# Dummy rows of the experts' regions written during the second attention instead of pads behind the counts

### What is the reference?

```
x = x + attn(ln(x))                                # first attention
q = ln(x) @ Wq.T + bq ; k, v = ctx @ Wk.T + bk, ctx @ Wv.T + bv
x = x + softmax(causal(q @ k.T / 8)) @ v @ Wo.T + bo     # second attention, 8 batches x 16 heads
h = ln(x)
probs = softmax(h @ router_w + router_b)           # 16 experts
topw, topi = top_k(probs, 4); topw /= sum(topw)
for each expert e:                                 # w1: 256 x 512, w2: 512 x 256
    x += (gelu(h @ w1[e] + b1[e]) @ w2[e] + b2[e]) * gate[:, e]
```

### What does the change do?

Every row of every region is written as a dummy row during the attention: three fills of 512 rows in each pair from n = 2 on, part by part over the 16 experts, 9 parts in all. The source is built at the start of the stage in room that the weights of experts 4 and 5 take later; it holds four kinds of dummy row numbers (experts 0, 1, 2, and all others). A batch's scatters wait for the fills of its part. The 32 pad transfers, their source, the position that VectorE computed for them and the wait on them go. Beside that, some steps of the plan move: `add_b2` and `store_x2` at p = 0 and `add_b2` at p = 7 go behind the scores of the last block, the transposition of x at p = 6 is split, and four buffers of rows and w1 are in use from tile 25 on instead of 23.

```diff
+PAD_STEP, PAD_KINDS = PAY - D, 4
+FILLS = -(-REGION // S)
+FILLS_A_PAIR = 3
...
-            middle += {..., 6: [("place", done)]}.get(p, [])
-            second += {..., 7: [("add_b2", (done, 0))]}.get(p, [])
+            middle += {..., 6: [("place", done)], 7: [("add_b2", (done, 0))] if coming < B else []}.get(p, [])
+            second += {1: [("output", (done, 1, 1))], 3: [("transpose_x3", (done, 1))]}.get(p, [])
...
         if done >= 1 and p == 0:
-            first += [("add_b2", (done - 1, 1)), ("store_x2", done - 1)]
+            middle += [("add_b2", (done - 1, 1)), ("store_x2", done - 1)]
...
-                       6: [("transpose_x", (coming, c)) for c in range(KC)]}.get(p, [])
+                       6: [(step, (coming, 1)) for step in ("transpose_x", "lower_x")]}.get(p, [])
+            ahead_of_max += [("transpose_x", (coming, 0))] if p == 6 else []
+            middle += [("lower_x", (coming, 0))] if p == 6 else []
...
+        finish += [("add_b2", (done, 0))] if n == B * PAIRS - 1 else []
...
-        plan += [*high_w2(*other), ("scores", (n, 1)), ("soften", (n, 1)), *low_w2(*other), *middle, ("even", (n, 1)), *second, *finish, *scatters]
+        second += [("fill", divmod(i, E)) for i in range(FILLS_A_PAIR * (n - 2), FILLS_A_PAIR * (n - 1)) if 0 <= i < FILLS * E]
+        plan += [*high_w2(*other), ("scores", (n, 1)), *ahead_of_max, ("soften", (n, 1)), *low_w2(*other), *middle, ("even", (n, 1)), *second, *finish, *scatters]
...
-        plan += {11: [("count_tiles", None), ("pad_rows", None)], ...
-        plan += [("pad", e_) for e_ in (2 * (j - 12), 2 * (j - 12) + 1) if 0 <= e_ < E]
+        plan += {11: [("count_tiles", None)], ...
...
+            elif step == "fill":
+                part, e_ = at
+                w.wait_ge(pad_set, "id")
+                w.wait_ge(filled[part % 2], (part - 2, E - 1, RT - 1) if part >= 2 else None, part >= 2)
+                first, last = e_ * REGION + part * S, e_ * REGION + min((part + 1) * S, REGION)
+                rows = rows_dram[first:last, :].rearrange("(n p a) c -> p n a c", p=P, a=RT)
+                for a in range(RT):
+                    start = (min(e_, PAD_KINDS - 1) * RT + a) * PAD_STEP
+                    sp.dma_start(rows[:, :, a, :], pads[:, start:start + PAY].rearrange("p (n c) -> p n c", n=1).broadcast_to(
+                        [P, (last - first) // ROWS, PAY])).then_inc(filled[part % 2].of((part, e_, a)), 16)
...
             elif step == "scatter":
                 b, part, n, blk = at
                 w.wait_ge(s_norm, (n, blk))
+                w.wait_ge(filled[b % 2], (b, E - 1, RT - 1))
...
-FEW, MORE, MORE_AT = 2, 4, 23
+FEW, MORE, MORE_AT = 2, 4, 25
...
             # load_x of the experts
-                w.wait_ge(padded, (E - 1, RT - 1), j >= SURE_TILES)
+                w.wait_ge(gone["filled"][(FILLS - 1) % 2], (FILLS - 1, E - 1, RT - 1))
...
-            elif step == "pad":
-                w.wait_ge(pad_at, 0)
-                w.wait_ge(pad_set, "id")
-                row = sp.value_load(pad_i[0:1, j:j + 1], min_val=0, max_val=E * REGION - ROWS)
-                for a in range(RT):
-                    sp.dma_start(rows_dram[bass.ds(row, ROWS), :].rearrange("(p a) c -> p a c", p=P)[:, a, :],
-                                 pads[:, a * PAD_STEP:a * PAD_STEP + PAY]).then_inc(padded.of((j, a)), 16)
...
-    out = nc.dram_tensor("out", (TOKENS + ROWS, D), F32, kind="ExternalOutput").ap()
+    out = nc.dram_tensor("out", (TOKENS + PAD_KINDS * ROWS, D), F32, kind="ExternalOutput").ap()
```

More of the change, by code:

```diff
@@ L39 @@
 PAY = D + 1 + E
-PAD_STEP = PAY - D
+PAD_STEP, PAD_KINDS = PAY - D, 4
+FILLS = -(-REGION // S)
 GATE_AT = (0, 32, 64)
@@ L111, in __init__ @@
         self.bqT, self.bkT, self.bvT = (sb(name, [P, PAIRS]) for name in ("bqT", "bkT", "bvT"))
-        self.spare, self.b2s = sb("spare", [P, PAY + (RT - 1) * PAD_STEP]), sb("b2s", [P, D], F32R)
-        self.bo = self.spare[:, 0:D]
+        self.bo, self.b2s = sb("bo", [P, PAY + (RT - 1) * PAD_STEP])[:, 0:D], sb("b2s", [P, D], F32R)
         self.rw, self.rb = sb("rw", [P, KC, E]), sb("rb", [P, E])
@@ L962, in attention_plan @@
             break
-        gap, first, middle, second = [], [], [], []
+        gap, first, ahead_of_max, middle, second = [], [], [], [], []
         if b >= 1 and p in V_EARLY:
@@ L970, in attention_plan @@
             first += {1: [("output", (done, 1, 0))], 3: [("transpose_x3", (done, 0))], 7: [("turn_gates", done)]}.get(p, [])
-            middle += {2: [("norm3", done)], 4: [("route", done)], 5: [("mark", done)], 6: [("place", done)]}.get(p, [])
-            second += {1: [("output", (done, 1, 1))], 3: [("transpose_x3", (done, 1))], 7: [("add_b2", (done, 0))]}.get(p, [])
+            middle += {2: [("norm3", done)], 4: [("route", done)], 5: [("mark", done)], 6: [("place", done)], 7: [("add_b2", (done, 0))] if coming < B else []}.get(p, [])
+            second += {1: [("output", (done, 1, 1))], 3: [("transpose_x3", (done, 1))]}.get(p, [])
         if p == 5:
@@ L1007, in attention_plan @@
             plan += [(step, at)] if here else []
-        plan += {11: [("count_tiles", None), ("pad_rows", None)], 13: [("find_owners", None)], 15: [("find_rows", None)],
+        plan += {11: [("count_tiles", None)], 13: [("find_owners", None)], 15: [("find_rows", None)],
                  14: [("store_x2", B - 1)]}.get(j, [])
         plan += [("scatter_last", i) for i in (2 * (j - 11), 2 * (j - 11) + 1) if 0 <= i < ALL_ROWS]
-        plan += [("pad", e_) for e_ in (2 * (j - 12), 2 * (j - 12) + 1) if 0 <= e_ < E]
     return plan
@@ L1058, in cross_attention @@
         q0_hi, k1, q0_lo, k0_hi, v0 = own("q0hi", [P, S], F32R), own_parts("k1"), own("q0lo", [P, S], F32R), own("k0hi", [P, S], F32R), own_v(0)
-        own("room_of_w2_hi_4_and_5", [P, 2 * WE])
+        pads = own("room_of_w2_hi_4_and_5", [P, 2 * WE])[:, 0:PAY + (PAD_KINDS * RT - 1) * PAD_STEP]
         q, k, v = [[q0_hi, q0_lo], q1], [[k0_hi, own("k0lo", [P, S], F32R)], k1], [v0, v1]
@@ L1081, in cross_attention @@
         v_tiles = [at for step, at in plan if step == "project_v"]
+        pad_set = signal("pad_set", ["zero", "id"])
+        filled = [landed(f"filled{odd}", [(i, e_, a) for i in range(odd, FILLS, 2) for e_ in range(E) for a in range(RT)]) for odd in range(2)]
         gates_zero, late_set = signal("gates_zero", [0]), signal("late_set", [0])
@@ L1398, in scalar @@
                 w.wait_ge(pv_pe, (end - 1, 1), at in (6, 7))
+                for i in (FILLS - 2, FILLS - 1):
+                    w.wait_ge(filled[i % 2], (i, E - 1, RT - 1), at in (4, 5))
                 w.wait_ge(k_pe, end, at >= 14)
@@ L1455, in vector @@
                 apply_norm(2, b, x1[b % 2], xn)
-            elif step == "transpose_x":
+            elif step == "lower_x":
                 b, c = at
@@ L1459, in vector @@
                 w.wait_ge(x_hi, at)
-                dve.tensor_tensor(lo[:, c, :], bank(step, at)[:], f32(hi[:, c, :]), op=ALU.subtract
+                dve.tensor_tensor(lo[:, c, :], bank("transpose_x", at)[:], f32(hi[:, c, :]), op=ALU.subtract
                                   ).then_inc(x_lo.of(at), 1)
@@ L1629, in gpsimd @@
                 i.then_inc(late_set.of(0), 1)
+                pool.memset(pads[:], 0.0).then_inc(pad_set.of("zero"), 1)
+                w.wait_ge(pad_set, "zero")
+                for i_ in range(PAD_KINDS * RT):
+                    at_ = ID + i_ * PAD_STEP
+                    i = pool.iota(pads[:, at_:at_ + 1].bitcast(I32), [[1, 1]], base=TOKENS + i_ // RT * ROWS + i_ % RT, channel_multiplier=RT)
+                i.then_inc(pad_set.of("id"), 1)
             elif step in ("find2", "find3"):
@@ L1662, in cross_attention @@
                          "b2_ev": b2_ev, "t_ev": t_ev, "pv_pe": pv_pe, "out_pe": out_pe, "c_lo": c_lo, "b1_in": b1_in, "t_dve": t_dve,
-                         "low_w2": low_w2, "low_late": low_late, "r_rows": r_rows, "r_dve": r_dve, "id_set": id_set}
-FEW, MORE, MORE_AT = 2, 4, 23
+                         "low_w2": low_w2, "low_late": low_late, "filled": filled, "r_rows": r_rows, "r_dve": r_dve, "id_set": id_set}
+FEW, MORE, MORE_AT = 2, 4, 25
 CHAIN_AT, CHAIN_END = 6, 15
-LATE_ROOM = 536
+LATE_ROOM = 552
 def experts(nc, sems, d, rows_dram, out, routing, held, ahead, kept, gone):
@@ L1675, in experts @@
         W2_hi, W2_lo = held["w2_hi"], held["w2_lo"]
-        ident, rows_i, xn3, pads = ahead.ident, kept.rows_i[(B - 1) % 2], kept.xn3, ahead.spare
+        ident, rows_i, xn3 = ahead.ident, kept.rows_i[(B - 1) % 2], kept.xn3
         b1T, tail, sent = kept.b1T, kept.tail, gone["scattered"]
@@ L1685, in experts @@
         b1 = kept.b1
-        tables, pad_i = Tables(sb, kept.scr), sb("pad_i", [1, E], I32)
+        tables = Tables(sb, kept.scr)
         sb("room_of_gates", [P, LATE_ROOM])
@@ L1701, in experts @@
         halves = [(j, u) for j in tiles for u in range(FC // 2)]
```

(3 more changed lines are left out.)

### What did one profiled run look like?

The page is one execution under the profiler, slowest core; times in us unless marked ns, Lnnn a source line. Parts: engine busy times, 40 slices in busy tenths (PEclk is TensorE's granted clock), DMA queues, the critical chain, the costliest instruction groups (busy, mean ns, idle before and its releaser), DMA issues.

```text
span 1686.2 us, 35837 instructions
## 1 busy us (share of the span) xinstructions
PE 1590.6 (94%) x12470; PEld 1338.1 (79%) x12470; DVE 1193.0 (71%) x2760; ACT 1072.4 (64%) x2702; POOL 511.3 (30%) x432
## 2 busy tenths in 40 slices
PE   5899989999999999999999999998999899999995
PEld 4788867777677677777776776776999899999995
DVE  6988947667777677677677777777886566666662
ACT  4555547666666676576666666666766566666663
POOL 3434400000210300301202103004567445654544
PEclk9999989999999999999999999998999999999998
DMA  3122110000110100200201102055779877777763
GB/s 99 38 88 76 38 63 2 1 26 2 46 46 2 62 30 1 87 5 19 74 1 47 46 1 82 11 167 175 171 189 278 207 173 177 180 172 169 179 157 39
DMA packets 94977, 144.55 MB, mean 86 GB/s; under 512 B 12576, under 2 KB 55120, under 8 KB 94800
## 3 DMA queue, kind: packets, MB, share of 16 engines
q1 hardware_dynamic: 64448, 102.19, 19.4%
q0 software_dynamic: 28896, 38.62, 12.3%
q10 hardware_dynamic: 1456, 1.44, 0.3%
HBM read 90.76 MB, written 51.46 MB: 84 GB/s over the span
## 4 chain that ended last, share of the span: by engine, by line
PE 57%; ACT 14%; DVE 8%; issue 3%; DMA 3%; SPq 1%; another core or an unknown queue 1%; POOL 0%; POOLq 0%; DVEq 0%; ACTq 0%
PE ex_H L1787 12%; PE ex_Y L1802 11%; ACT xa_prob L1354 7%; PE xa_work L1194 6%; PE xa_work L1252 5%; PE xa_S L1223 5%; PE xa_work L1269 5%; PE xa_work L1240 5%; PE xa_work L1205 4%; ACT xa_probT L1368 4%; DVE xa_nmax L1478 2%; PE ex_X L1769 2%; DVE xa_prob L1490 2%; DMA out<-ex_y,ahead_bits 1%; DVE xa_q1lo L1471 1%
## 5 line engine op out<-in xcount | busy, mean ns | idle before, releaser
L1354 ACT ACTIVATE xa_prob<-xa_S,xa_nmax 128x512 f32<-128x512 f32 (+3 forms) x512 | 266.4, 535 | 128.3 <-DVE xa_nmax L1478 127.6
L1904 POOL DMA_INDIRECT out<-ex_y,ahead_bits x158 | 258.3, 1635 | 233.3 <-ACT ex_y L1835 107.3
L1787 PE MATMUL ex_H<-ex_xT,ex_w 128*128 128x256 f32 x1896 | 249.4, 288 | 3.3 <-DVE ex_xT L1869 3.3
L1787 PEld LDWEIGHTS ex_H<-ex_xT,ex_w 128*128 128x128 f32 x1896 | 235.2, 194 | 3.5 <-issue 3.5
L1802 PE MATMUL ex_Y<-experts_w_hi,ex_hT 128*128 x1264 | 236.5, 280 | 0.0
L1478 DVE TENSOR_REDUCE xa_nmax<-xa_S 128x2 f32<-128x1024 f32 (+3 forms) x256 | 197.9, 815 | 8.9 <-remote 7.5
L1802 PEld LDWEIGHTS ex_Y<-experts_w_hi,ex_hT 128*128 128x128 f32 x1264 | 198.7, 188 | 0.0
L1656 POOL DMA_INDIRECT expert_rows<-kept_xn,kept_rows x112 | 111.4, 995 | 279.2 <-DVE xa_prob L1490 254.4
L1368 ACT ACTIVATE xa_probT<-xa_work 128x512 f32<-128x512 f32 x256 | 140.7, 603 | 78.5 <-PE xa_work L1240 77.0
L1875 DVE TENSOR_TENSOR ex_hT<-ex_h,ex_hT 128x512 fp32r<-128x512 f32 x158 | 108.8, 693 | 97.6 <-ACT ex_hT L1827 87.8
L1802 PE MATMUL ex_Y<-experts_w_lo,ex_hT 128*128 x632 | 176.3, 279 | 0.0
(11 more groups left out here) (371 smaller groups left out, 3613.6 us busy)
## 6 DMA issues: line engine op xcount, KB each, us to landing
ex_w_raw<-in_w SPq DMA_DIRECT2D x28, 512.0 KB
kept_x<-expert_rows SPq DMA_DIRECT2D x51, 273.0 KB
ahead_ctx<-in_w SPq DMA_DIRECT2D x26, 512.0 KB
ahead_x<-in_w SPq DMA_DIRECT2D x25, 512.0 KB
kept_xn<-expert_rows SPq DMA_DIRECT2D x28, 273.0 KB
experts_w_lo<-in_w SPq DMA_DIRECT2D x6, 1024.0 KB, 5.6
expert_rows<-ahead_spare SPq DMA_DIRECT2D x32, 136.5 KB
a_x<-in_x SPq DMA_DIRECT2D x8, 512.0 KB, 4.7
```

The costliest lines, as they stand in the source:

```text
L1354: m = act.activation(prob[n % 2][:, odd, PROB_AT[i]:PROB_AT[i] + width], SB[slot[at]][:, odd, col:col + width], ACT.Exp, bias=nmax[n % 2][ ...
L1787: m = pe.matmul(bank[:, (f % 2) * ROWS:(f % 2 + 1) * ROWS], ww[:, c, f * P:(f + 1) * P], xx[:, c, :], start=(i == 0), stop=(i == len(terms ...
L1904: pool.indirect_dma_start(out, bass.IndirectOffsetOnAxis(tail[j % NT][:, a, 0:1].bitcast(I32), 0), y[j % NY][:, a, :], None, compute_op=AL ...
```

### How long did it take before?

| what | value |
|---|---|
| median of 3 runs | 1699.07 us (1691.48 to 1699.19) |
| profiled execution, its own time | 1687.96 us |
| its span | 1686.2 us |
| mean granted TensorE clock | 0.986 |
| TensorE busy | 1590.6 us, 94% of the span |
| VectorE, ScalarE, GpSimd busy | 1193.0, 1072.4, 511.3 us |
| DMA, whole span | 144.55 MB, mean 86 GB/s |
| DMA share, 900 to 1000 us | 0.11 |
| DMA share, 1200 to 1400 us | 0.83 |

### What was predicted before the run?

The prediction took TensorE to bound the kernel through the second attention, and the DMA for some 90 us of the experts' stage. It summed 8.5 + 3.5 - 2 = 10 us and predicted 1688 us, range 1675 to 1704.

### What happened to the run time?

New time over old: 0.984, so faster.

| | before | after |
|---|---|---|
| median, first comparison | 1699.13 us (4 runs, 1691.48 to 1699.37) | 1668.08 us (4 runs, 1666.28 to 1675.62) |
| ratio, first comparison | | 0.984 (0.9804 to 0.9875) |
| median, second comparison | 1690.67 us (11 runs) | 1663.59 us (5 runs) |
| ratio, second comparison | | 0.9839 (0.981 to 0.9869) |
| span of the profiled execution | 1686.2 us | 1673.9 us (second one: 1666.8 us) |

The change is faster by 1.6%, 27 to 31 us; 1688 us was forecast, 1675 at the low end. The chip of the first comparison is not on record, and the second one was made on chip 11. Times of different chips differ by several microseconds for the same kernel (the kernel before: 1688.97 us on chip 6, 1690.67 on chip 11, 1699.13 in the first comparison), so kernels run on different chips are compared by their ratios to the kernel before.

What follows compares the result with a forecast made beforehand.

Steps and rivals of the forecast that it cites:

- 3.5 us forecast: Attention: the b2 addition behind the scores and the earlier transposition give back 0.5 us per batch, 3 to 4 us in all.
- 1.5 us of idle TensorE at a batch's start: Attention, start of a batch: TensorE loses about 1.5 us, 14.52 busy of 16, with the DMA share at 0.29.
- 8.5 us forecast: Experts' stage, 1250 to 1340 us: taking out the 32 pad transfers gives 8 to 9 of 12.4 us back.
- the 12.4 us that the count of missing matmuls gave: Experts' stage, 1250 to 1340 us: 106 matmuls short, at 30 us for 257 about 12.4 us lost.
- sized by their share of the DMA's traffic: Experts' stage: the pads, 4.5 MB, are two thirds of the excess of 22.3 MB moved against 15.6 MB.
- named the buffers as a cost: Experts' stage: last scatters, two x buffers kept longer and the new tables' load keep the rest of the 12.4 us.
- The 2.8 us that the prediction gives beside it: Experts' stage, 1250 to 1340 us: TensorE's longest waits are for loads of rows, 4.6 and 2.8 us.
- 2 us of cost forecast: Attention: the fills, 76 MB in bursts, cost 2 us, for the first batch's weight load and late loads of x1.
- The rival that each batch loses 2 to 3 us to late loads: Attention: unpaced fills ahead of loads in SyncE's queue cost 20 us, time 1709 us; slower by over 0.5% had chance 0.14.
- TensorE is full behind it, so the gain reaches the end: Behind the experts' DMA-bound stretch: TensorE is full, so the 8 to 9 us gained there reach the kernel's end.

### Why the change is faster, and why the prediction was too small

The kernel after takes 1668.08 us against 1699.13 (ratio 0.984), and 1663.59 against 1690.67 on chip 11 (0.9839), where 1688 had been forecast with 1675 as the low end. The direction was right and the two places of gain were named, but the sizes were wrong, the attention's most of all, and one of the gains was put down to the wrong cause in part.

**The main cause is the moved steps of the attention's plan, about half of the gain; the dummy rows are behind only a part of the other half.** The moved steps alone, with no fill and all pads in place, gave a ratio of 0.9924 (12.1 us by the medians). The fills with the pads gone and the later change of buffers, in the old order of the plan, gave 0.9914 (13.5 us). The product is 0.9839, the ratio of the whole. Of the second half some 6 us of the traces are the pads' absence and some 5 us the change from two buffers to four at tile 25 instead of 23, which has nothing to do with dummy rows either.

**The moved steps: 3.5 us forecast, the step that failed.** The prediction read 1.5 us of idle TensorE at a batch's start and allowed 0.5 us of it per batch to come back. With the moved steps alone, pairs 0 to 63 take 893.3 us against 907.4. The step over the b2 matmuls and addition gives 1.4 to 1.5 us in each of six batches, nearly the whole idle time. The steps that end a batch, where the transposition of x was split, give another 0.5 us each, which the prediction had merged with the first. 6 x 1.46 + 7 x 0.52 is 12.4 us of the 14.1; 0.9 us more lie in the very first step, whose length varies by 1.2 us among kernels with the same order. The two parts of the reorder are told apart by their place in the trace, not by a kernel with one of them. The b2 step stood between the projections of keys and queries. In the batch looked at, TensorE's two b2 matmuls put off the queries' projection by 0.61 us, the queries' low part (VectorE's, made from the high part of ScalarE) started 0.72 us later and the maximum of the last block 1.36 us later, and TensorE's next scores start exactly 1.36 us later: this chain of VectorE, ScalarE and the two score buffers had no slack. VectorE's addition did not hold up the low part, since VectorE idled 0.48 us behind it for the queries' high part; what makes the 0.64 us between the low part and the maximum stays open. There was no reason in the rows for a third; the delay of an instruction on that chain counted in full.

**The experts' stage: 8.5 us forecast.** Tiles 12 to 24 took 87.2 us and take 76.1 and 75.7, a gain of 11 us, close to the 12.4 us that the count of missing matmuls gave. The prediction gave it all to the pads, sized by their share of the DMA's traffic, and named the buffers as a cost. With the pads put back on top of the change the stretch takes 82.0 us, so their absence is worth 6 us. The trace points at SyncE's queue more than at the traffic: with the pads the queue waited for others only 2.0 of 54 us (15.9 without them) and issued a tile's load 5.8 to 7.9 us ahead of the eviction of its rows instead of 9.0 to 11.0, while at a DMA share of 0.99 the kernel after issued 256 matmuls in 30 us, its full rate. With four buffers from tile 23 instead of 25 the stretch takes 80.8 us, so the later change of buffers is worth 5 us. TensorE's longest wait, 4.6 us for a load into a buffer that is also the source of the last scatters, was the buffers' own: putting them in use at 23 again brought a wait of 4.1 us back with no pad in the kernel. (The 2.8 us that the prediction gives beside it as a longest wait are two waits together, the longer one 2.1 us.)

**The fills: 2 us of cost forecast, none found.** The whole change adds 71.6 MB (216.14 - 144.55), and in stretches where the fills raise the DMA share from 0.17 to 0.79 TensorE is busy 57.96 of 60 us as before. The attention is not longer. The rival that each batch loses 2 to 3 us to late loads fell with that. The Trainium skill, SBUF — State Buffer, "Who interferes with whom", says that DMA never contends with a compute engine; the trace agrees, with 905.8 us for the attention against 907.4. It remains open whether a kernel whose loads have less slack would see them late.

**"TensorE is full behind it, so the gain reaches the end": this failed in the profiles.** Tiles 36 to 42 took 36.8 us and take 47.3 and 46.6. Some 10 us are given back. The results of neighbouring experts' tiles may meet in a row of `out`, so by the code GpSimd waits, for the first and second tile of an expert, until the adds of the one or two tiles before have landed. In the profile after, the adds of tiles 33, 34 and 35 start 9.4 and 9.8 us apart, where TensorE makes a tile in 6.1 us. Three buffers of results and five of tails (the copies of a tile's row numbers and gates) cover that for some tiles, then VectorE waits 5.5 us for a landed add, ScalarE and TensorE behind it. Executions that reach tile 36 earlier mostly lose more: at 1367, 1372, 1373 and 1378 us the stretch took 46.6, 45.3, 47.3 and 43.4 us, at 1387 and 1397 us it took 36.8. But two kernels that came there at 1377 and 1379 us took only 38.5 and 38.4. So the pace of the landing adds is part of it, and what sets that pace was not tried.

**What stays open.** The second profile after is 19.4 us shorter than that of before, while the medians differ by 27 to 31. The profiled execution of the kernel before was faster than all its other runs (1687.96 us, with a median of 1699.13 in that comparison), and its runs spread over 15 us on chip 11 (1681.82 to 1696.94). The spread of the kernel after is 6 to 9 us. That the kernel before loses some more in its full DMA stretch or to late adds in its usual execution is possible but was not seen in a trace. The prediction's terms, 8.5, 3.5 and -2, would give 1689 us from 1699.07, not 1688; that changes nothing here. Whether four kinds of dummy row help is open too: with one kind the kernel's ratio was 0.987 (0.9829 to 0.9911), which overlaps that of the whole change, with no stretch of the table longer by more than 1.7 us.

### What carries over to other kernels?

An auxiliary step put ahead of a softmax chain costs its whole delay if the chain has no slack, once per repetition; find its place by comparing step lengths in two traces. Here nearly all of the 1.5 us of idle time that followed it came back. Look at every engine's part of such a step: here two small matmuls of TensorE started the delay, and VectorE had idle time behind its addition. Initialising rows early, while the DMA idles, can beat patching them late between urgent loads, even at 17 times the bytes (76 MB against 4.5): what the stretch can spare counts, not the sum. Before a wait for a load is put down to traffic, look at what the load itself waits for, here a buffer still in use as a scatter's source; and when one stage gets faster, expect the next serial chain, here the ordered adds, to take part of it. And count what a queue has to issue per tile: the pads filled the time of the one that issues the loads.

### What did the runs show of the hardware?

With the fills in it, a 16 us stretch moved 247 GB/s at a DMA share of 0.83, where the kernel before moved 101 GB/s at 0.29. The fills write rows of 1092 bytes from a repeated source in SBUF. GpSimd's scatter instructions beside them did not get longer (mean 995 ns before, 992 ns after). The Trainium skill, DMA: Bandwidth & Descriptors, "Issuing engines are not separate DMA queues", says that transfers of all engines interleave on the same 16 DMA engines; no run here shows the interleaving, only the mean share of the 16. What I had not expected is how little a full share says by itself: from 1280 to 1310 us the kernel before had 1.00 and issued 231 matmuls, the kernel after 0.99 and 256.
